# Four quarters on two engines for the last tile's integers, and tile 1's silus in one run, in a gated cross-attention and ternary feed-forward kernel

### Which function is being tuned?

```python
def bit_linear(x, w, b):
    gamma_x = jnp.clip(jnp.max(jnp.abs(x), axis=-1, keepdims=True), 1e-05, None)
    scale_x = 127.0 / gamma_x
    x_dq = jnp.clip(jnp.round(x * scale_x), -128.0, 127.0) / scale_x
    ...
    w_dq = jnp.clip(jnp.round(w / gamma_w), -1.0, 1.0) * gamma_w
    ...
    return jnp.einsum('bsd,hd->bsh', x_ste, w_ste) + b
gate = jax.nn.silu(bit_linear(x, gate_w, gate_b))    # (4, 512, 2048)
val = bit_linear(x, val_w, val_b)
return bit_linear(gate * val, out_w, out_b)
...
x = x + jnp.tanh(g_xattn[0]) * _L0_xattn_ref(_layernorm(x, axis=-1), ctx_512, ...)
x = x + jnp.tanh(g_ffn[0]) * _L0_ffn_ref(_layernorm(x, axis=-1), ...)
```

### Which lines change?

On ScalarE, tile 1's third and fourth silu run ahead of tile 0's two subtractions. For the last tile, the maximum of the second half is one reduction over 1024; the floor (the larger of the first half's maximum and 1e-5) is taken earlier, and one operation joins it with the second maximum and divides by 127. The scaling is done by quarters of 512; in each half ScalarE subtracts the first quarter and VectorE the second, and each half's transpose waits for both.

```diff
--- before.py
+++ after.py
@@ -161,7 +161,7 @@
         below1 = sb("below1", [P, 1], F32)
         below2 = sb("below2", [P, 1], F32)
         rest = sb("rest", [P, 3, 2], F32)
-        hm = sb("hm", [P, 2, 3], F32)
+        hm = sb("hm", [P, 2, 2], F32)
         ah = sb("ah", [P, 2, 8], F32)
 
         B01 = pb("B01", [P, 2, 512])
@@ -377,10 +377,9 @@
                                      half.to_broadcast((32, 2, 512))).then_inc(l_b, 16)
             def turn_hidden(t, s, i):
                 for q in range(2):
-                    if young(t, NT - 1) or q == 0:
-                        sp.wait_ge(f_hq, 2 * t + q + 1)
-                    else:
-                        sp.wait_ge(f_hl, 1)
+                    sp.wait_ge(f_hq, 2 * t + q + 1)
+                    if not young(t, NT - 1):
+                        sp.wait_ge(f_hl, q + 1)
                     if old(t, 2) and q == 0:
                         sp.wait_ge(f_o, t - 1)
                     sp.dma_start_transpose(out=hqT[:, s, 8 * q:8 * q + 8, :], in_=hq[:, s, 1024 * q:1024 * q + 1024])\
@@ -716,14 +715,22 @@
                     act.wait_ge(f_x2, t)
                 act.activation(outcome, (B7, B6)[s][:, :], ACT.Copy, scale=ah[:, s, 4:5]).then_inc(f_res, 1)
 
-            def hidden_whole(t, s, i, halves=2):
-
-                for q in range(halves):
+            def hidden_whole(t, s, i):
+
+                for q in range(2):
                     act.wait_ge(f_hr, 2 * t + q + 1)
                     if old(t, 2):
                         act.wait_ge(l_hT[s][q], 16 * i)
                     half = slice(1024 * q, 1024 * q + 1024)
                     act.activation(hq[:, s, half], hid[:, s, half], ACT.Copy, bias=-ROUND).then_inc(f_hq, 1)
+
+            def last_quarters():
+
+                for q in range(2):
+                    act.wait_ge(f_hr, 2 * (NT - 1) + 2 * q + 1)
+                    act.wait_ge(l_hT[1][q], 16 * (NT // 2 - 1))
+                    quarter = slice(1024 * q, 1024 * q + 512)
+                    act.activation(hq[:, 1, quarter], hid[:, 1, quarter], ACT.Copy, bias=-ROUND).then_inc(f_hq, 1)
 
             def open_gate(t, s, c):
 
@@ -737,10 +744,12 @@
                 act.wait_ge(f_s, t + 1)
                 open_gate(t, s, 0)
                 open_gate(t, s, 1)
-                if old(t, 1):
+                if old(t, 2):
                     hidden_whole(t - 1, 1 - s, i - 1 + s)
                 open_gate(t, s, 2)
                 open_gate(t, s, 3)
+                if not old(t, 2) and old(t, 1):
+                    hidden_whole(t - 1, 1 - s, i - 1 + s)
                 if young(t, NT - 2):
                     x_integers(t + 2, s, i + 1)
 
@@ -749,7 +758,7 @@
             pairs(act, 4, NT - 4, forward)
             for t in range(NT - 4, NT):
                 forward(t, t % 2, t // 2)
-            hidden_whole(NT - 1, 1, NT // 2 - 1, halves=1)
+            last_quarters()
 
 
         @block.tensor
@@ -1347,18 +1356,11 @@
                 dve.tensor_reduce(hm[:, s, q:q + 1], hid[:, s, 1024 * q:1024 * q + 1024], X, ALU.max,
                                   apply_absolute_value=True).then_inc(f_hm, 1)
 
-            def last_max(c):
-
-                dve.wait_ge(f_h, NC * (NT - 1) + c + 1)
-                dve.tensor_reduce(hm[:, 1, c - 1:c], hid[:, 1, 512 * c:512 * c + 512], X, ALU.max,
-                                  apply_absolute_value=True).then_inc(f_hm, 1)
-
             def quantise_hidden(t, s, part):
 
                 if part == 0:
-                    parts = 2 if young(t, NT - 1) else 3
-                    dve.wait_ge(f_hm, 2 * t + parts)
-                    dve.tensor_reduce(ah[:, s, 0:1], hm[:, s, 0:parts], X, ALU.max).then_inc(f_hs, 1)
+                    dve.wait_ge(f_hm, 2 * t + 2)
+                    dve.tensor_reduce(ah[:, s, 0:1], hm[:, s, 0:2], X, ALU.max).then_inc(f_hs, 1)
                 elif part == 1:
                     dve.wait_ge(f_hs, 4 * t + 1)
                     dve.tensor_scalar(ah[:, s, 1:2], ah[:, s, 0:1], EPS, 1.0 / 127.0, ALU.max, ALU.mult).then_inc(f_hs, 1)
@@ -1370,16 +1372,35 @@
                     for q in range(2):
                         half = hid[:, s, 1024 * q:1024 * q + 1024]
                         dve.tensor_scalar(half, half, ah[:, s, 2:3], ROUND, ALU.mult, ALU.add).then_inc(f_hr, 1)
-                    if not young(t, NT - 1):
-                        dve.wait_ge(f_hr, 2 * NT)
-                        dve.wait_ge(l_hT[s][1], 16 * (NT // 2 - 1))
-                        dve.tensor_scalar(hq[:, s, 1024:2048], hid[:, s, 1024:2048], -ROUND, None, ALU.add).then_inc(f_hl, 1)
                 else:
                     if not young(t, NT - 1):
                         dve.wait_ge(f_x3, 1)
                     elif old(t, 2):
                         dve.wait_ge(f_res, t - 1)
                     dve.tensor_scalar(ah[:, s, 4:5], scl[:, 5:6], ah[:, s, 1:2], None, ALU.mult).then_inc(f_hs, 1)
+
+            def floor_last():
+
+                dve.wait_ge(f_hm, 2 * NT - 1)
+                dve.tensor_scalar(ah[:, 1, 0:1], hm[:, 1, 0:1], EPS, None, ALU.max).then_inc(f_hs, 1)
+
+            def quantise_last():
+
+                n = 4 * (NT - 1)
+                dve.wait_ge(f_hm, 2 * NT)
+                dve.wait_ge(f_hs, n + 1)
+                dve.tensor_scalar(ah[:, 1, 1:2], hm[:, 1, 1:2], ah[:, 1, 0:1], 1.0 / 127.0, ALU.max, ALU.mult).then_inc(f_hs, 1)
+                dve.wait_ge(f_hs, n + 2)
+                dve.reciprocal(ah[:, 1, 2:3], ah[:, 1, 1:2]).then_inc(f_hs, 1)
+                dve.wait_ge(f_hs, n + 3)
+                for q in range(2):
+                    for k in range(2):
+                        quarter = slice(1024 * q + 512 * k, 1024 * q + 512 * k + 512)
+                        dve.tensor_scalar(hid[:, 1, quarter], hid[:, 1, quarter], ah[:, 1, 2:3], ROUND, ALU.mult, ALU.add)\
+                           .then_inc(f_hr, 1)
+                    dve.wait_ge(f_hr, 2 * (NT - 1) + 2 * q + 2)
+                    dve.wait_ge(l_hT[1][q], 16 * (NT // 2 - 1))
+                    dve.tensor_scalar(hq[:, 1, quarter], hid[:, 1, quarter], -ROUND, None, ALU.add).then_inc(f_hl, 1)
 
             def result(t, s):
 
@@ -1427,9 +1448,9 @@
                 nx(2)
                 nx(3)
                 nx(4)
+                if not young(t, NT - 1):
+                    floor_last()
                 mix_hidden(t, s, 2)
-                if not young(t, NT - 1):
-                    last_max(2)
                 mix_hidden(t, s, 3)
 
             x_unscale(0, 0)
@@ -1453,9 +1474,8 @@
             pairs(dve, 4, NT - 4, forward)
             for t in range(NT - 4, NT):
                 forward(t, t % 2, 0)
-            last_max(3)
-            for part in range(4):
-                quantise_hidden(NT - 1, 1, part)
+            hidden_max(NT - 1, 1, 1)
+            quantise_last()
             result(NT - 3, 1)
             quantise_hidden(NT - 1, 1, 4)
             result(NT - 2, 0)
```

### Where does the old version spend its time?

One profiled execution on the slowest core, in us unless ns is written; L12 is line 12 of the kernel. 1 busy time (PEld: TensorE's weight loads), 2 busy tenths in 40 slices (PEclk: granted clock), 3 DMA queues, 4 the chain that ended last, 5 costly groups with the idle time before them and its releaser, 6 DMA issues.

```text
span 474.3 us, 7117 instructions
## 1 busy us (share of the span) xinstructions
PE 461.9 (97%) x2342; PEld 227.3 (48%) x2342; DVE 391.8 (83%) x725; ACT 298.4 (63%) x426; POOL 125.0 (26%) x199
## 2 busy tenths in 40 slices
PE   7997999999999999999998999999999999999996
PEld 6775784444344445444543444344444444444442
DVE  2378777668968989999999988999998988888783
ACT  3665997775666888888876647454654445554440
POOL 0000000002222222222222221344444444443510
PEclk9999999999999999999999999999999999999999
DMA  8997000047699999999869945233434444333444
GB/s 256 336 391 326 1 0 1 18 160 265 164 283 229 246 315 266 247 246 270 188 147 202 217 128 78 59 64 63 109 82 92 90 91 91 81 80 82 103 68 111
DMA packets 124606, 74.06 MB, mean 156 GB/s; under 512 B 100384, under 2 KB 107040, under 8 KB 124064
## 3 DMA queue, kind: packets, MB, share of 16 engines
q1 hardware_dynamic: 123744, 73.36, 61.4%
q10 hardware_dynamic: 832, 0.33, 0.3%
HBM read 45.61 MB, written 4.19 MB: 105 GB/s over the span
## 4 chain that ended last, share of the span: by engine, by line
PE 70%; DVE 15%; ACT 6%; DMA 3%; SPq 3%; issue 2%; POOL 0%; ACTq 0%; DVEq 0%; POOLq 0%
PE B L1008 24%; PE B L1033 12%; PE B L917 7%; PE B L947 7%; PE B L890 6%; DVE RA L1198 5%; PE B L859 4%; ACT RA L615 2%; PE B L1000 2%; DVE RA L1190 2%; DVE ssum L1282 2%; SPq L333 2%; DMA RA<-L_ffn_gate_w 1%; PE B L844 1%; ACT RA L622 1%
## 5 line engine op out<-in xcount | busy, mean ns | idle before, releaser
L1008 PE MATMUL B<-GA,RA 128*128 128x512 bf16 x512 | 116.4, 380 | 0.0
L917 PE MATMUL B<-GA,RA 128*128 128x512 f16 x384 | 86.1, 379 | 1.7 <-DVE RA L1270 1.7
L947 PE MATMUL B<-VA,RA 128*128 128x512 f16 x384 | 85.5, 379 | 0.3 <-DMA RA<-RA 0.2
L1008 PEld LDWEIGHTS B<-GA,RA 128*128 128x128 bf16 x512 | 47.3, 98 | 60.2 <-issue 7.5
L731 ACT ACTIVATE GA<-B,unscale 128x512 f32<-128x512 f32 x64 | 43.1, 685 | 28.5 <-PE B L1008 27.1
L1033 PE MATMUL B<-VA 128*128 128x512 bf16 x256 | 59.8, 379 | 1.0 <-DVE XA L1389 1.0
L917 PEld LDWEIGHTS B<-GA,RA 128*128 128x128 f16 x384 | 37.1, 98 | 48.7 <-issue 5.6
L947 PEld LDWEIGHTS B<-VA,RA 128*128 128x128 f16 x384 | 37.1, 98 | 44.5 <-issue 1.6
L1341 DVE SCALAR_TENSOR_TENSOR VA<-B,unscale,GA 128x512 f32<-128x512 f32 x64 | 47.0, 747 | 13.0 <-PE B L1008 10.6
L446 POOL TENSOR_TENSOR RA<-RA,rsum 128x1024 f32<-128x1024 f32 x16 | 34.8, 2177 | 85.3 <-DVE rsum L1286 85.3
L1033 PEld LDWEIGHTS B<-VA 128*128 128x128 bf16 x256 | 24.9, 98 | 31.5 <-DVE XA L1389 1.5
(11 more groups left out here) (134 smaller groups left out, 669.0 us busy)
## 6 DMA issues: line engine op xcount, KB each, us to landing
RA<-L_ffn_gate_w SPq DMA_DIRECT2D x16, 512.0 KB, 4.5
RA<-L_ffn_out_w SPq DMA_DIRECT2D x16, 512.0 KB, 4.5
RA<-L_ffn_val_w SPq DMA_DIRECT2D x16, 512.0 KB, 5.1
VA<-L_xattn_Wq SPq DMA_DIRECT2D x4, 1024.0 KB, 12.1
XA<-L_xattn_Wo SPq DMA_DIRECT2D x4, 1024.0 KB, 13.5
XA<-x SPq DMA_DIRECT2D x4, 1024.0 KB, 7.9
out<-XA SPq DMA_DIRECT2D x16, 256.0 KB, 2.2
VA<-L_xattn_w_kc_q SPq DMA_DIRECT2D x4, 384.0 KB, 5.4
```

The lines of the kernel that those rows point to most:

```text
L917: mm = pe.matmul(B01[:, half, :], xnT[:, s, xp, m, :], GA[:, gp, m, b, 512 * half:512 * half + 512], start=(n == 0), stop=(n == 3 * DM - 1))
L947: mm = pe.matmul(B45[s][:, :], probT[:, s, pp, j, :], VA[:, b, vp, j, :], start=(j == 0 and n == 0), stop=(j == NJ - 1 and n == 2))
L1008: mm = pe.matmul(bank, xqT[:, s, m, :], w[:, c // 2, 2 * (c % 2):2 * (c % 2) + 2, :, m, :], start=(first and m == 0), stop=(not first and ...
```

### How fast was the old version?

| | |
|---|---|
| median of three runs | 476.31 us (476.26 to 477.08) |
| profiled execution | 476.12 us, its span 474.3 us |
| granted TensorE clock | 1.00 of full speed |
| PE busy | 461.9 us, 97% of the span |
| DVE (VectorE) busy | 391.8 us, 83% |
| ACT (ScalarE) busy | 298.4 us, 63% |
| POOL (GpSimd) busy | 125.0 us, 26% |
| chain that ended last | PE 70%, DVE 15%, ACT 6%, DMA 3%, SPq 3% |

### What happened to the run time?

Change in run time: -0.25%.

The changed kernel took 474.89 us, the median of seven runs (474.40 to 475.52), against 476.31 for the kernel before (475.00 to 477.08 over seven runs). The ratio is 0.9975, with a 95% interval of 0.9963 to 0.9987: faster by 0.6 to 1.8 us. The profiled execution took 474.89 us; its span is 473.1 us instead of 474.3.

A forecast was written before the change was run, and what follows sets the result against it. TensorE was taken to bound the kernel where the change acts, its matmuls having two holes. Savings of 0.76 us at the first and 0.66 us at the last took 476.31 to 474.9 us, range 474.2 to 475.8.

The forecast's parts named there:

- The first hole closes whole: At tile 2's bias rows, TensorE's stop behind ScalarE's integers of tile 0 goes away: 0.76 us saved.
- Tile 0's integers, put behind the silus, still come in time: Integers end at about 304.95 and 305.9; the first transpose lands near 308.2, before its projection wants it at 308.8.
- Nothing of the first saving is lost on the way to the end: Between the two holes, products TensorE waits for are 2 us or more ahead, so the 0.76 us reaches the end.
- The single maximum and the shorter chain: Last tile: one maximum over 1024 ends at 461.5 as before; one small reduction less brings the scaling forward 0.18 us.
- The quarters: Last tile's first half: two overlapped scalings of 512, 0.5 us each, and a subtraction of about 0.4; 0.48 us saved.
- The second half is not in the way: Last tile's second half is ready at about 464.6 and lands near 467.85, before it is wanted at 468.4.
- the last hole: TensorE's stop of 1.00 us before the last tile's projection; TensorE was to start 0.66 us earlier there.

### Why was the prediction right?

The kernel became 1.42 us faster by the medians (476.31 to 474.89, ratio 0.9975 with an interval of 0.9963 to 0.9987), and 474.9 was forecast. **The cause is that two holes in TensorE's work became shorter: one that ScalarE's order made at tile 2, and one before the last projection, which waits for the last tile's integers from VectorE and ScalarE and for their transpose.** Bias rows are the four small matmuls with which TensorE opens each half tile; they wait for the silus that free the gate's banks. With tile 1's silus moved ahead alone, TensorE went from the bias rows of tile 1's second half to those of tile 2 in 3.89 us instead of 4.72; with the last tile's part alone, it went from the start of the last three projections to tile 15's in 7.50 us instead of 8.07. From tile 0's first bias rows to tile 15's projection the trace of the changed kernel is 1.42 us shorter (175.08 instead of 176.50); that execution began the feed-forward 0.19 us later, and the spans differ by 1.2. The agreement of the median to 0.01 us is partly luck, as single runs of the changed kernel differ by 1.1 us and the forecast's errors in single steps, listed below, come to 0.16 us.

- **The first hole closes whole (forecast 0.76 us).** Right, and a little small. The idle 0.76 us is gone, by 0.83 us in the distance of the two starts: where nothing holds the bias rows they start 0.07 us before the end that the profile gives the matmuls ahead of them (304.82 against 301.26 + 3.63 = 304.89). With only this reorder undone, the changed kernel had the hole back at 0.89 us, released by the silu.
- **Tile 0's integers, put behind the silus, still come in time.** Right. Tile 0's transpose goes out 1.42 us later (304.86 instead of 303.44) and lands at 308.06; its projection was wanted at 308.61. The margin is 0.55 us. The forecast had 308.2 against 308.8; the latter was read 0.15 us too late, as the projection's start before, 309.41, less 0.76 is 308.65.
- **Nothing of the first saving is lost on the way to the end.** Missed, by 0.12 us between tile 2 and tile 4. The forecast said that the products that TensorE waits for are 2 us or more ahead. That held from tile 3's second half on (318.95 against 321.66), but at tile 2's second half the last product of tile 1 ended at 309.18 for a start at 310.43, 1.25 us ahead, and the silus that the same start waits for were not counted at all. Those of tile 4 ended 0.95 us before they were wanted in the kernel before (332.73 against 333.68), and in the changed one at 332.95, 0.07 us after the 332.88 at which TensorE was ready; its bias rows started at 333.00. So 0.12 us of the saving was lost there. The silus stood behind an outcome that waits for GpSimd; with that outcome put behind them, they ended at 330.37. GpSimd does not come earlier when TensorE does: in all six profiled executions the sum that the outcome waits for ended 40.05 to 40.09 us after tile 0's first bias rows. So how much comes back depends on how early TensorE arrives. It was 0.12 and 0.13 us where TensorE had gone from tile 0's first bias rows to tile 1's second half in 9.93 and 9.94 us, and 0.06 us where it had taken 10.01. Counted to tile 4's second half the silus' new order is worth 0.85 to 0.88 us each time (42.00 to 42.02 us from tile 0's first bias rows, against 42.87 and 42.88 with the old order).
- **The single maximum and the shorter chain (forecast 0.18 us).** The mechanism is right, the size is not: 0.12 us. The forecast took off the small reduction and did not count that the joined operation is longer than the one it replaces. With this part kept and the quarters undone, the transpose went out 4.62 us after the last projections began, against 4.74. The one operation that joins floor, maximum and division takes 0.21 us, where the reduction and the scaling it replaces took 0.16 and 0.15.
- **The quarters (forecast 0.48 us of the 0.66).** Right: 0.46 us (4.62 to 4.16). Two engines do the half at the same time: before, its scaling of 0.75 us and ScalarE's subtraction of 1.06 us followed each other; now two scalings take 0.88 us together and VectorE's own subtraction 0.43, while ScalarE's 0.63 us hides behind them.
- **The second half is not in the way.** Right. It is ready at 463.92 us and goes out at about 464.1, behind the first in the queue; with 3.2 us it lands at 467.3, and is wanted 1.8 us after 466.08.

The forecast sum for the last hole was 0.66 us and 0.55 was measured (0.12 and 0.46 make 0.58 at the transpose's issue, and the way from there to the matmul took 3.36 us instead of 3.33); for the way between the holes 0 was forecast and 0.12 lost; the first hole gave 0.07 us more than forecast. By these three places the trace has 1.26 us against the 1.42 of the forecast. The missing 0.16 us is what the traced execution of the kernel before had lost between tile 0 and tile 1's second half (10.09 us instead of 9.93). There the hole at tile 2 swallowed it; the changed kernel has no hole there to swallow it in.

The Trainium skill, "VectorE: DVE Perf Modes", section "The TRN2 errata — SBUF-src ops pay a fixed extra latency per instruction", says that an operation pays a fixed latency of its own, so that many small tiles pay it many times. This case's traces agree: VectorE's scaling took 751 ns for 1024 elements and 482 ns for 512, so 482 - (751 - 482) = 213 ns do not shrink, and for ScalarE's subtraction, 1057 and 630 ns, it is 203 ns. The quarters paid because the second engine's share ran beside the first's, not because four operations are cheaper than two.

What remains of the last hole is 0.45 us, which is the landing of one transpose (3.36 us from its issue to the matmul) that 7.07 us of projections do not cover. It was not tried to shorten it.

### What carries over to other kernels?

When the bounding engine shows a few short holes, look at what stands ahead of its releaser in the releaser's own queue: work that nobody needs yet can step behind. Before counting the saving as kept, check the next places where the same queue releases the bounding engine; a margin smaller than what the bounding engine gains takes part of it back. Here the margin was 0.95 us; counted from tile 0's first bias rows TensorE came 0.99 us earlier (41.88 instead of 42.87) and the silus ended 0.03 later (41.95 instead of 41.92), so they were 0.07 us late, and the bias rows started 0.05 us after them. A single quantity that every later step waits for, at the end of a kernel, can be worth splitting over two engines even where each piece costs some 0.2 us of its own; here the split gave 0.46 us.

### What was not expected?

The same instructions ahead of the change reached the feed-forward at 290.16 to 292.00 us in six profiled executions, a spread of 1.84 us, more than the change brings. With such a spread, twelve runs could not tell 0.5 us from nothing (intervals of 0.9969 to 1.0005 and 0.9965 to 1.0003). The distances between TensorE's starts repeat better with the same code: within 0.02 us where nothing ahead varies (3.88 to 3.89, and 7.50 to 7.52), within 0.07 us otherwise at tile 4 (28.12 to 28.19) and at the old last hole (8.07 and 8.13), and within 0.13 us at the old first hole (4.72 and 4.85). The size of the first hole varies too: where TensorE had lost 0.15 us in tile 0's second half (16 matmuls in 3.78 us instead of 3.63) the hole was 0.76 us, and where it had lost 0.03 us (3.66) it was 0.89 us. What TensorE loses early, it waits less for the silus later; in the changed kernel the wait at tile 4 does the same (0.12 us, or 0.06 where 0.08 more had been lost early). A difference of 0.1 us between two single executions is therefore not yet the change's.
